# Another fixed order of VectorE's and ScalarE's work beside one matmul stream

## What was changed

Six kinds of table entries get other values; the code that reads them is the same. UNITS is the order of the 32 units; STATS_AT places the statistics matmuls; OUT_DVE and OUT_ACT say which engine empties which step and after which unit; SQ_AT places the squares; HAAR_* the horizontal Haar rows; BN_* the statistics of chunks; V_BEFORE the places of GpSimd's four convolutions among its vertical sums.

```diff
--- before.py
+++ after.py
@@ -75,8 +75,7 @@
 
 C_ORDER, D_ORDER = order(2, (0, 1, 4, 7, 2, 3, 5, 6)), order(3, (0, 1, 4, 7, 2, 3, 5, 6))
 A_ORDER, B_ORDER = [(0, q) for q in range(POS)], [(1, q) for q in range(POS)]
-UNITS = (B_ORDER[0:8] + A_ORDER[0:4] + C_ORDER[0:5] + A_ORDER[4:6] + C_ORDER[5:6] + A_ORDER[6:8] + C_ORDER[6:7] +
-    D_ORDER[0:3] + C_ORDER[7:8] + D_ORDER[3:8])
+UNITS = B_ORDER[0:8] + A_ORDER[0:4] + C_ORDER[0:7] + A_ORDER[4:8] + D_ORDER[0:1] + C_ORDER[7:8] + D_ORDER[1:8]
 NU = len(UNITS)
 READ = [1 + max(UNITS.index((0, 2 * pb + j)) for j in range(2)) for pb in range(PAIRS)]
 
@@ -85,27 +84,27 @@
 OF_EVENT = {g: i for i, g in EVENTS.items()}
 TURN = {0: 1, 2: 2, 3: 3, 1: 4}
 
-STATS_AT = {(3, 3): 0, (12, 0): 2, (22, 3): 3, (29, 2): 1, (31, 1): 4}
-
-OUT_DVE = {4: [3], 6: [5], 8: [8], 11: [11], 13: [12], 17: [17], 18: [18], 19: [19], 23: [23]}
-OUT_ACT = {2: [0], 3: [1, 2], 6: [4], 7: [6], 8: [7], 10: [9, 10], 14: [13], 15: [14], 16: [15], 17: [16], 20: [20],
-    22: [21, 22], 25: [24], 26: [25], 27: [26], 28: [27], 29: [28], 30: [29], 31: [30]}
-
-SQ_AT = {4: [0, 1, 2], 5: [3], 7: [4, 5, 6], 8: [7], 11: [8, 9, 10], 13: [11, 12], 15: [13], 16: [14],
-    19: [15, 16, 17], 20: [18], 22: [19, 20], 23: [21], 25: [22, 23], 26: [24], 29: [25], 30: [26, 27, 28, 29],
+STATS_AT = {(4, 0): 0, (12, 0): 2, (22, 3): 3, (30, 0): 1, (31, 0): 4}
+
+OUT_DVE = {3: [2], 6: [5], 8: [8], 14: [13, 14], 17: [17], 18: [18], 19: [19], 23: [23], 28: [27], 30: [29]}
+OUT_ACT = {1: [0], 2: [1], 4: [3, 4], 7: [6], 8: [7], 10: [9, 10], 11: [11], 13: [12], 16: [15], 17: [16], 20: [20],
+    22: [21, 22], 25: [24], 26: [25], 27: [26], 28: [28], 31: [30]}
+
+SQ_AT = {4: [0, 1, 2, 3, 4], 6: [5, 6], 8: [7], 10: [8], 11: [9, 10, 11], 14: [12], 15: [13], 18: [14],
+    20: [15, 16, 17, 18], 22: [19, 20], 23: [21], 25: [22, 23], 26: [24], 29: [25], 30: [26, 27, 28, 29],
     31: [30, 31]}
 
-HAAR_OWN = {2: [4], 7: [5], 8: [6, 7]}
-HAAR_NEXT = {22: [0], 24: [1, 2], 31: [3]}
-
-BN_A = {1: [4], 3: [5, 6, 7]}
-BN_C = {6: [0, 1], 7: [2, 3], 10: [4, 5, 6, 7]}
-BN_D = {13: [0], 15: [1], 16: [2, 3], 18: [4], 19: [5], 20: [6, 7]}
-BN_A_NEXT = {19: [0], 23: [1], 26: [2], 28: [3]}
-BN_B_NEXT = {25: [0, 1], 26: [2], 28: [3], 29: [4, 5, 6, 7]}
+HAAR_OWN = {0: [4], 7: [5], 9: [6], 11: [7]}
+HAAR_NEXT = {22: [0], 25: [1, 2], 31: [3]}
+
+BN_A = {0: [4, 5, 6], 2: [7]}
+BN_C = {6: [0, 1, 2], 7: [3], 10: [4, 5, 6, 7]}
+BN_D = {16: [0, 1, 2, 3], 18: [4, 5], 20: [6], 21: [7]}
+BN_A_NEXT = {19: [0], 25: [1], 29: [2, 3]}
+BN_B_NEXT = {26: [0, 1], 27: [2, 3], 28: [4, 5], 29: [6, 7]}
 
 LOADS_AT = (1, 1, 0, 2)
-V_BEFORE = [3, 6, 8, 8]
+V_BEFORE = [3, 5, 8, 8]
 
 EDGES_FROM = 1
```

## The program it belongs to

```python
x = x + _L0_conv_ref(_gn(x), ...)   # channels 0-63: Haar, 3x3 depthwise taps, inverse Haar; then BN scale and SiLU on all 256
x = x + _L1_conv_ref(_gn(x), P, mask, eye)
# _gn: mean and variance over (8 channels, H, W) of an image
# _L1_conv_ref: W = softplus(P) * mask + EPS * eye;  einsum('oi,bihw->bohw', W, x)
```

## Where the time went without the edit

| what | value |
|---|---|
| median of 3 runs | 2382.44 us |
| profiled execution, its own time | 2369.27 us |
| span in the profile | 2367.4 us |
| TensorE matmul busy | 1928.2 us (81%) |
| VectorE busy | 1879.0 us (79%) |
| ScalarE busy | 1703.9 us (72%) |
| GpSimd busy | 1381.6 us (58%) |
| HBM traffic over the span | 227 GB/s |
| chain that ended last | PE 35%, DVE 31%, DMA 11%, issue 9% |

### Profiler output for the unedited kernel

One profiled execution on the slowest core, in us unless ns is written; L12 is line 12 of the kernel. 1 busy time (PEld: TensorE's weight loads), 2 busy tenths in 40 slices (PEclk: granted clock), 3 DMA queues, 4 the chain that ended last, 5 costly groups with the idle time before them and its releaser, 6 DMA issues.

```text
span 2367.4 us, 35074 instructions
## 1 busy us (share of the span) xinstructions
PE 1928.2 (81%) x8608; PEld 856.0 (36%) x8608; DVE 1879.0 (79%) x4299; ACT 1703.9 (72%) x2398; POOL 1381.6 (58%) x1574
## 2 busy tenths in 40 slices
PE   0009889798898979899798888879888997979999
PEld 0004333343343434344343333334333343433454
DVE  6878888888888888888888887888888888888500
ACT  1757868687786768778686776868778687878833
POOL 4857656584765648466574855657476565847100
PEclk9999999899998989899898999989899998989999
DMA  7306857576685757667575676757667575766434
GB/s 299 142 0 214 293 209 271 196 267 230 233 292 198 263 202 250 246 241 271 207 269 213 242 257 224 258 200 280 239 233 276 216 269 209 284 223 242 171 147 151
DMA packets 214176, 540.28 MB, mean 228 GB/s; under 512 B 16448, under 2 KB 17344, under 8 KB 213952
## 3 DMA queue, kind: packets, MB, share of 16 engines
q1 hardware_dynamic: 213952, 537.84, 62.7%
HBM read 269.34 MB, written 268.44 MB: 227 GB/s over the span
## 4 chain that ended last, share of the span: by engine, by line
PE 35%; DVE 31%; DMA 11%; issue 9%; ACT 4%; POOLq 4%; DVEq 2%; POOL 2%; SPq 1%; ACTq 0%
PE mm L316 35%; DMA xs<-in_x 9%; DVE bnst L570 9%; DVE xs L640 7%; POOLq L451 3%; DVE stage L648 3%; DVE sm L532 3%; ACT silu L385 2%; DVEq L608 2%; DVE cpad L581 2%; POOL lv L452 2%; DVE st L609 1%; DVE lhs L678 1%; ACT junk L359 1%; DVE silu L535 1%
## 5 line engine op out<-in xcount | busy, mean ns | idle before, releaser
L316 PE MATMUL mm<-xs,lhs 64*128 64x512 f32 x8192 | 1881.6, 614 | 64.1 <-DVE stage L648 38.9
L316 PEld LDWEIGHTS mm<-xs,lhs 64*128 64x128 f32 x8192 | 811.5, 193 | 1061.2 <-issue 906.8
L640 DVE SCALAR_TENSOR_TENSOR xs<-xs,silu 128x1024 f32<-128x1024 f32 x512 | 617.6, 1213 | 147.2 <-ACT silu L385 113.7
L570 DVE BATCH_NORM_STATS2 bnst<-xs 128x6 f32<-128x512 f32 x1024 | 636.8, 680 | 55.1 <-DMA xs<-in_x 54.3
L455 POOL TENSOR_TENSOR u<-u,lv 128x512 f32<-128x512 f32 x512 | 650.3, 1270 | 42.7
L351 ACT ACTIVATE stage<-mm,bias 128x1024 f32<-128x1024 f32 x377 | 415.4, 1105 | 312.4 <-PE mm L316 279.5
L385 ACT ACTIVATE silu<-xs,pas_b,pas_s 128x1024 f32<-128x1024 f32 x384 | 457.2, 1199 | 246.5 <-DVE pas_b L633 134.7
L359 ACT ACTIVATE junk<-xs 128x1024 bf16<-128x1024 f32 x512 | 537.1, 1049 | 15.5 <-DVE xs L640 4.8
L452 POOL TENSOR_SCALAR lv<-cpad,cn 128x512 f32<-128x512 f32 x512 | 354.5, 692 | 89.1 <-issue 89.1
L486 POOL TENSOR_SCALAR lv<-xs,cn 128x512 f32<-128x512 f32 x128 | 89.6, 700 | 427.4 <-DMA xs<-in_x 293.6
L382 ACT ACTIVATE silu<-u,acts 128x256 f32<-128x256 f32 x512 | 259.1, 556 | 55.3 <-POOL u L462 54.5
(11 more groups left out here) (63 smaller groups left out, 347.5 us busy)
## 6 DMA issues: line engine op xcount, KB each, us to landing
xs<-in_x SPq DMA_DIRECT2D x512, 512.0 KB, 5.0
out_x<-stage SPq DMA_DIRECT2D x512, 512.0 KB, 3.3
stage<-in_P_t SPq DMA_DIRECT2D x1, 256.0 KB, 6.5
stage<-in_mask_t SPq DMA_DIRECT2D x1, 256.0 KB, 6.7
stage<-in_eye_t SPq DMA_DIRECT2D x1, 256.0 KB, 7.5
cn<-in_params SPq DMA_DIRECT2D x1, 111.0 KB, 6.3
```

The costliest lines, as they stand in the source:

```text
L316: last = pe.matmul(mm[m][:, bank * HALF:(bank + 1) * HALF], lhs[lanes, g, out_columns(g, m)], xs[lanes, slot(g, q, wrap), h * HALF:(h + 1) ...
L570: last = dve.bn_stats(bnst[:, g % 2, 2 * q + h, :], chunk_of(g, q, wrap)[:, h * HALF:(h + 1) * HALF])
L640: dve.scalar_tensor_tensor(out=x1, in0=x1, scalar=1.0, in1=silu[:, (i % 2) * CHUNK:(i % 2 + 1) * CHUNK], op0=ALU.mult, op1=ALU.add, accum_ ...
```

## On the chip

New time over old: 0.9703, so faster.

The changed kernel takes 2306.81 us, the median of 4 runs (2306.29 to 2314.62), beside 2382.53 us of the kernel before on the same chip: a ratio of 0.9703, 95% interval 0.9681 to 0.9724, 76 us less.

What follows compares the result with a forecast made beforehand. The prediction took TensorE's fixed-order matmuls as the pace, except where it stands for VectorE. Its terms summed to 15 x (-0.9 - 0.2 + 0.6) = about -8 us, to 2375 us, range 2345 to 2398.

Steps and rivals of the forecast that it cites:

- One image takes 146 us: Steady-state image loop: TensorE's fixed-order matmuls set the pace, except where it stands for VectorE; one image takes 146 us.
- Step 5's stand for VectorE: TensorE at step 5: moving step 3's eviction to ScalarE removes most of a 0.93 us stand, gaining 0.7 to 0.9 us.
- Step 11's eviction: Step 11's eviction also leaves VectorE's scales, but step 12 runs at the low clock and covers it: gain 0.2 us.
- Group 1's product would come 1.6 us later: Next image's group 1 statistics: VectorE stands for a load until about 991.4, so the product comes 1.6 us later than 999.67.
- the stand of 7.91 us: TensorE before group 1's product: the product stands 1.7 us of matmuls later in its order, so this stand stays.
- From group 1's product to the last one 8.1 us instead of 9.1: With two matmul groups fewer there, VectorE's and ScalarE's chain sets this stretch: 8.1 us instead of 9.1.
- end part: Group 1's product through the last statistics product: later product and shorter stretch together give a net loss of 0.6 us.
- The stands before groups 2's and 3's products: TensorE before these statistics products: stands follow from loads after steps 8 and 19, which keep their places.
- The sum, 0.5 us an image: Whole image: gains of 0.9 and 0.2 us less a loss of 0.6, times 15, about -8 us.
- A slower outcome, 2397 us: VectorE late at unit 14 and the A chunks after: third group's stand grows 1.5 us; slower by over 0.2%, chance 0.28.

## Review

### Why the prediction was wrong

TensorE makes the products of an image in 32 steps, into two tiles in turn; a step has to wait until VectorE or ScalarE has emptied the step two before it (an eviction). At fixed places in between stand the small statistics products of groups 0, 2, 3 and 1 and a last one; the hand-over is the 16 small products that form the next image's bias. Meanwhile VectorE and ScalarE go through the 32 units (chunks) of the next image in a fixed order, and after each statistics product VectorE makes the group's scales. A stand is time in which TensorE waits.

**The main cause.** The time falls because TensorE stands less between the hand-over and group 3's product. That stretch took 91.0 us of each image before and 87.0 after, 3.9 us of the 4.3 that an image gains. Of the 3.9 us, 2.1 are stands for evictions that VectorE or ScalarE makes late (2.6 us before, 0.5 after), 0.9 are stands for statistics (0.8 of them before group 0's product) and 0.9 are busy time, with a higher granted clock up to group 0's product. With the changed tables up to unit 21 alone the kernel takes 0.9727 of the time before, with all of them 0.9703. It takes three parts at once: the new places of the evictions and squares, group 0's chunk statistics in unit 0, and the new order of the units. With one taken back, the changed kernel goes from 0.9703 to 0.9941 (two evictions on VectorE behind the scales), 0.9946 (old group 0) and 1.0046 (old order of units). The evictions and squares alone make the kernel before 2.3% slower. What is not separated is the share, inside each part, of single entries, such as the convolution's place or the four chunks of group 3 in one unit.

**One image takes 146 us.** The rows of the prediction all come from one image, and it was the longest of the fourteen, 146.0 us; their mean is 138.97. Each of the two kernels has two such images, in which TensorE waits 5 to 6 us after the hand-over for nothing that the profile shows ("issue"):

```profile
874.58 16.07 PE L316 MATMUL mm<-xs,lhs 64*128 64x512 f32 x64 [6.23 <-issue]
```

It had no stand before group 0's product, where TensorE stood 0.75 to 1.40 us in 10 of the 14, and it was the only one without a stand for step 11's eviction. In the next image, one of the usual kind:

```profile
1031.25 0.38 PE L289 MATMUL silu<-st,cn 128*128 128x2 f32 x2 [1.16 <-DVE st L610]
```

**Step 5's stand for VectorE, 0.7 to 0.9 us, would go.** It did: 1.15 us an image before, nothing after for VectorE in that stage and 0.10 for ScalarE. The reason given, that ScalarE makes this eviction instead, is not enough: with this one and step 11's moved alone, step 6 stood 0.98 us for ScalarE instead, and the kernel took 1.0009 of the time before.

**Step 11's eviction would bring only 0.2 us, because step 12 runs at the low clock and covers it.** This is the first step that failed. In the one image read, the 16 records after group 2's product took 5.9 us at a granted clock of 0.50. In the other 13 TensorE stood for VectorE's evictions in this stage, 1.34 us an image over all 14: about 2 us in the eight in which the clock stayed at 1.00, and 0.3 to 0.74 us in the five in which it was low for a part of that time. The kernel before, one image on (TensorE's timeline):

```profile
1063.31 2.85 PE L316 MATMUL mm<-xs,lhs 64*128 64x512 f32 x12
1068.14 34.86 PE L316 MATMUL mm<-xs,lhs 64*128 64x512 f32 x160 [1.99 <-DVE stage L648]
```

and the same image by windows (PE, PEld, DVE, ACT and POOL busy, then granted clock, DMA share, GB/s):

```profile
1063.40:1066.20 2.80, 2.75 (x12) 0.98 (x12) 2.49 (x14) 0.63 (x2) 2.46 (x4) 1.00 0.56 224
1066.20:1068.10 1.90, 0.00 (x0) 0.00 (x0) 1.82 (x5) 1.13 (x1) 1.73 (x2) 1.00 0.00 0
```

At full clock step 12 is done in 2.85 us and TensorE idles 1.99 us, while VectorE is busy with the scales and the eviction. The stage from group 2's product to group 3's fell by 1.36 us, where about 0.2 was forecast.

**Group 1's product would come 1.6 us later, since VectorE would stand for a load of 5.5 us before chunks 4 and 5, and the stand of 7.91 us before that product would stay.** The second miss: it came 0.70 us later (33.99 us after group 3's instead of 33.29). As it stands 1.7 us of matmuls later in TensorE's order, the stand fell, from 8.25 to 6.58 us an image. VectorE in the changed kernel (timeline):

```profile
1096.82 1.28 DVE L647 TENSOR_SCALAR stage<-mm,bias 128x1024 f32<-128x1024 f32 x1
1098.02 2.46 DVE L569 BATCH_NORM_STATS2 bnst<-xs 128x6 f32<-128x512 f32 x4
1100.40 1.20 DVE L639 SCALAR_TENSOR_TENSOR xs<-xs,silu 128x1024 f32<-128x1024 f32 x1
1101.53 2.46 DVE L569 BATCH_NORM_STATS2 bnst<-xs 128x6 f32<-128x512 f32 x4
1105.12 1.29 DVE L569 BATCH_NORM_STATS2 bnst<-xs 128x6 f32<-128x512 f32 x2 [1.12 <-DMA xs<-in_x]
1107.62 1.29 DVE L569 BATCH_NORM_STATS2 bnst<-xs 128x6 f32<-128x512 f32 x2 [1.21 <-DMA xs<-in_x]
```

Chunks 4 and 5 are read at 1098.02 without a wait. Their loads were issued at 1094.55 and 1095.13 and landed in 3.3 and 4.0 us; in the image that was read, the same two took 3.3 and 5.2 us. The 5.5 us were those of another load, that of chunk 7. The waits are where they were, at the last two chunks, whose last load is issued only once step 28 has been emptied and its store issued. In the chain of waits of the changed kernel:

```profile
1100.64 6.96 DMA xs<-in_x
```

That load took 7.0 us where the one read before took 5.5.

**From group 1's product to the last one 8.1 us instead of 9.1.** Right in the time, 8.04 and 9.11, and TensorE now stands 1.46 us an image there for VectorE's sums, as the step said. Between the two products stand three matmul groups fewer (16 records instead of 28), not two. With the 0.70 us above this end part is worth 0.4 us, not the forecast loss of 0.6. The changes from unit 22 on, put into the kernel before alone, made it 15 us faster (0.9931), most of it after the hand-over: 0.66 us an image less up to group 0's product. That the one matmul group more between the last product and the hand-over does this, by shortening TensorE's stand there from 2.30 to 1.50 us, is argued, not shown.

**The stands before groups 2's and 3's products would stay.** Right: 2.11 us an image before and 2.19 after, 0.46 and 0.29.

**The sum, 0.5 us an image.** It was 4.3. Of the miss of 3.80 us, 1.16 lie at step 11's term (1.36 instead of 0.2) and 0.97 at the end part (a gain of 0.37 instead of a loss of 0.6). The other 1.67 us lie between the hand-over and group 2's product, where 2.57 us went instead of 0.9: 0.8 us an image of stands before group 0's product went too, which the sum did not have, and busy time fell, with the granted clock at 0.93 instead of 0.89 there. The sum also left out what the other moves do. Those of the units, of the chunks and of GpSimd's work were put at nothing, and they are what keeps the new evictions from standing behind something else: taken back alone, group 0's part costs 2.4% and the order of the units 3.4%.

**A slower outcome, 2397 us, if VectorE came late at unit 14 and a statistics stand grew by 1.5 us.** VectorE does stand there for step 14, 2.15 us at 1047.78, and nothing follows from it: TensorE runs 172 records without a stand.

The Trainium skill, in "PSUM — Partial Sum Buffer", section "Engine vs sequencer instructions", says that the queues of ScalarE, VectorE and GpSimd are strictly first in, first out. The traces agree: with the old order of units an eviction stood ready behind an 8.59 us wait for GpSimd and four squares, and TensorE stood 4.50 us for it.

### What to carry to other kernels

Where engines run fixed orders and pass few buffers in turn, a place in the order cannot be priced alone: a stand that one move takes away goes to the next step unless its eviction is early too. Price such a change by following every engine's order through one image, and test it by taking single parts back from the changed kernel, as parts added to the old one may show nothing or a loss. Before a term is read off one period of a loop, the waits over all periods should be added up: here the one image read was the only one of fourteen without the stand in question, and the longest.

### What the runs showed of the hardware

The granted clock after a stand differs from one image to the next in the same kernel. By windows of the changed kernel, right after group 2's product:

```profile
1035.10:1040.00 4.90, 4.90 (x13) 2.21 (x14) 4.39 (x21) 3.60 (x5) 4.31 (x6) 0.50 0.25 96
1168.90:1171.70 2.80, 2.80 (x13) 1.07 (x12) 2.49 (x14) 1.89 (x3) 2.46 (x4) 1.00 0.81 298
```

After a stand of 2.75 us TensorE ran at 0.50 (1.2 GHz) for 4.9 us, after one of 0.84 us in the next image at 1.00 (2.4 GHz). In the image after that, a stand of 2.74 us was followed by a clock of 1.00 as well. So a stand may cost its length, or by an estimate from the first line (4.9 us at half the clock) about 2.5 us more, and neither its length nor a single image tells which.

Loads of 512 KB issued within 7 us of the same image took from 3.3 us to 7.0 us to land; the median of all 512 loads of the changed kernel is 5.1.
